# A masked-softmax tile loop: VectorE masks two of twelve exponentials, ScalarE takes over two copies

## The chip, the cores and the metric

The kernel runs on one core of one Trainium2 chip. The metric is the device time of one execution in microseconds (us). A core has five engines that run side by side, each through its own list of instructions in order: TensorE (matmuls and transposes), VectorE, ScalarE, GpSimd and SyncE, which here only moves data. They wait for each other through semaphores.

## The reference

Two layers over x of shape (4, 1024, 128), with a layer normalisation behind each:

```python
def reference(x, ...):
    x = _layernorm(x + attention(x))    # linear attention, 16 heads, a convolution, a GELU network
    x = _layernorm(x + experts(x))
    return x

def experts(x):                          # 8 heads, 32 x 32 = 1024 reachable experts
    xn = _rmsnorm(x, gamma)
    q = (xn @ wq.T).reshape(B, N, 2, HEADS, DIM_KEY).transpose(2, 0, 1, 3, 4)
    sim = jnp.einsum('pbnhd,hkpd->pbnhk', q, keys)
    sx, ix = top_k(sim[0], 16); sy, iy = top_k(sim[1], 16)
    all_scores = (sx[..., :, None] + sy[..., None, :]).reshape(B, N, HEADS, 256)
    scores, pk = top_k(all_scores, 16)
    indices = ...                        # expert of each chosen pair, ix * 32 + iy
    h = jnp.einsum('bnd,bnhkd->bnhk', xn, table_down[indices])
    h = gelu(h) * softmax(scores)
    return jnp.einsum('bnhk,bnhkd->bnd', h, table_up[indices])
```

The kernel gathers no rows. For each token it makes a weight for all 1024 experts: the exponential of an expert's score where that score is at least the token's sixteenth best (its cut, tau), and zero elsewhere; the weights of the eight heads are added up, multiplied with the GELU values of all experts, and multiplied with the table.

## The kernel before

The first stages (attention, the first normalisation, the GELU values of all experts for a group of tokens) are not touched. The change lies in the last stage, the expert pass. Its 4096 tokens make 32 tiles of 128, in two groups of 16; a group's first two and last two tiles are written out, the twelve between are a loop whose body is two tiles. The order of each engine's work is written out by hand: each engine has a function `tile` that lists its steps for one tile, and between the engines there are only counting semaphores.

Six of the eight heads go the long way, "a". A head has 1024 scores, two halves of 512, so a tile has 12 blocks, n = 0 to 11. For each block:

- fill (`a_fill`, L868): TensorE writes the 128x512 scores into one of three banks of PSUM (`ps`, bank n % 3), by a matmul of the turned parts `splitT` (in `att_lo`) with a 0/1 matrix;
- cut (`a_cut`, L1188): ScalarE makes Relu((tau - score) * 2^60) from the bank, a huge number where the score is under the cut (`pen`, bf16);
- penalty (`a_penalty`, L874): TensorE subtracts `pen` from the bank, by a matmul with minus the identity;
- weight (`a_weight`, L1195): ScalarE takes the exponential of the bank (`mexp`), which is zero where the penalty was;
- turn (`a_turn`, L557): TensorE transposes the 512 columns in four matmuls and adds them up over the heads in PSUM. The bank is free for the fill of block n + 3 once the exponential is done.

The other two heads go the way "d": GpSimd multiplies exponentials out (L488) and adds two heads (L497), TensorE fills the scores (L554, 128x512), and VectorE compares and multiplies in one instruction (`d_cut`, L1621).

Meanwhile VectorE finds the cuts of the next tile: `best8` (L1532), `drop8`, `next8`, `pair_sums` (L1549, L1553), `pairs8` (L1562), `pairs_drop8` (L1566, eight replacements), `pairs_next8` (L1571), `cuts` (L1577 to L1597; L1578 makes the differences `gap`). The softmax sum of the next tile goes through three engines: ScalarE's exponential of `gap` (`gap_exp`, L1199), VectorE's sum (`weight_sum`, L1601), ScalarE's logarithm (`log_sum`, L1203), VectorE's biases (L1606, L1607), GpSimd's `shift` (L475, L478), ScalarE's `factors` (L1208). Further steps: `scores` of the tile after the next (TensorE, L554, 128x256; ScalarE copies them out, L1181), `turn_parts` (TensorE transposes the split scores of the next tile into bank 3, half by half) and `parts_out` (VectorE copies bank 3 into `splitT`, L1614, twice a tile), `outputs` (L910) and their moments (L1633), `times_hidden` (L1628).

Where these steps stand in a tile: TensorE's step n is penalty n, then what is tied to n, then fill n + 2, then turn n - 1. ScalarE's step n is cut n, then weight n - 1, then what is tied to n: the scores at 4, the exponential of `gap` at 8, the logarithm at 9, the factors at 11. At its start VectorE does `LOOP_ALIGN` increments of a semaphore that nobody waits for (L1274), which shift its later instructions in its program.

## Time and profile before

| | |
|---|---|
| time, median of 3 runs | 806.45 us (805.45 to 810.17) |
| the profiled execution | 810.97 us, its span 809.2 us |
| TensorE, share of the span with a matmul running | 96% |
| ScalarE | 83% |
| VectorE | 80% |
| GpSimd | 47% |
| mean granted TensorE clock | 0.985 of full speed |

The span runs from the first to the last instruction of the profiled execution; its own time also has what lies around it. Busy shares are averages over stages: the expert pass takes from about 245 us to the end, with the GELU values of the second group in its middle. Instructions of one engine overlap a little in the records, so what one costs its engine is the distance to the next start, not its length. A line like L1195 is a line of the kernel before.

### The profile page before, as it was taken

How to read it: one execution, taken by the hardware profiler on the slowest of the kernel's cores; microseconds unless marked ns; L12 is line 12 of the kernel's file. 1: busy time of each engine (PE TensorE's matmuls, PEld its weight loads, DVE VectorE, ACT ScalarE, POOL GpSimd, SP SyncE). 2: the span in 40 equal slices, each digit the busy share in tenths (PEclk: the TensorE clock that was granted, in tenths of full speed). 3: DMA queues.
4: the chain of work that ended last, by engine and by line, in shares of the span. 5: the costliest groups of instructions: out<-in, count | busy, mean ns of one | idle time of the engine just before them, and what ended most of it. 6: DMA issues, size and time to landing. Idle time of an engine off the chain costs nothing.

```text
span 809.2 us, 18606 instructions
## 1 busy us (share of the span) xinstructions
PE 778.9 (96%) x4525; PEld 609.0 (75%) x4525; DVE 647.8 (80%) x3415; ACT 673.2 (83%) x1173; POOL 380.8 (47%) x450
## 2 busy tenths in 40 slices
PE   7999999899697999999999999989999999999997
PEld 4545567565485888888888888867888888888886
DVE  3888878631977999999999999419999999999982
ACT  3776635454988999999999999799999999999995
POOL 0002143253334656565656657326565656565652
PEclk9999999899798999999999999999999999999999
DMA  6000002000000000000000000000000000000000
GB/s 180 1 0 1 1 0 58 1 0 0 10 8 8 2 21 11 10 10 16 13 10 10 10 19 12 14 1 8 11 12 19 10 10 10 13 16 10 6 12 10
DMA packets 23482, 11.60 MB, mean 14 GB/s; under 512 B 2428, under 2 KB 23312, under 8 KB 23440
## 3 DMA queue, kind: packets, MB, share of 16 engines
q1 hardware_dynamic: 23440, 11.11, 5.0%
q8 instruction: 17, 0.28, 0.1%
q14 instruction: 25, 0.20, 0.1%
HBM read 4.81 MB, written 2.10 MB: 9 GB/s over the span
## 4 chain that ended last, share of the span: by engine, by line
PE 83%; DVE 9%; ACT 4%; issue 2%; POOL 1%; DMA 0%; ACTq 0%; DVEq 0%; POOLq 0%
PE ps L557 27%; PE ps L554 12%; PE ps L868 12%; PE ps L874 10%; PE ps L910 7%; PE ps L781 4%; PE ps L820 2%; PE ps L822 2%; PE ps L821 2%; DVE arena L1339 1%; PE ps L773 1%; PE ps L697 1%; PE ps L774 1%; PE ps L775 1%; ACT arena L1188 1%
## 5 line engine op out<-in xcount | busy, mean ns | idle before, releaser
L557 PE MATMUL ps<-ident,arena 128*128 128x128 f32 x1901 | 289.7, 274 | 5.0 <-DMA arena<-in_x 4.6
L1195 ACT ACTIVATE arena<-ps,arena 128x512 f32<-128x512 f32 x384 | 277.4, 722 | 1.2 <-PE ps L874 1.1
L1188 ACT ACTIVATE arena<-ps,arena 128x512 bf16<-128x512 f32 x384 | 274.9, 716 | 1.9 <-PE ps L868 1.2
L557 PEld LDWEIGHTS ps<-ident,arena 128*128 128x128 f32 x1901 | 238.2, 141 | 44.4 <-issue 7.4
L868 PE MATMUL ps<-sel,att_lo 128*128 128x512 f32 x384 | 191.5, 499 | 1.2 <-ACT arena L1195 0.7
L488 POOL TENSOR_TENSOR arena<-arena 128x512 f32<-128x512 f32 x128 | 131.9, 1053 | 104.8 <-DVE arena L1553 100.4
L874 PE MATMUL ps<-arena,neg_ident 128*128 128x512 bf16 x384 | 146.7, 382 | 7.7 <-ACT arena L1188 7.7
L497 POOL TENSOR_TENSOR arena<-arena 128x512 f32<-128x512 f32 x64 | 82.0, 1280 | 102.9 <-DVE arena L1621 102.9
L1621 DVE SCALAR_TENSOR_TENSOR arena<-ps,arena 128x512 f32<-128x512 f32 x128 | 95.7, 748 | 39.0 <-PE ps L554 37.1
L868 PEld LDWEIGHTS ps<-sel,att_lo 128*128 128x128 f32 x384 | 73.1, 190 | 19.4 <-ACT arena L1195 14.2
L910 PEld LDWEIGHTS ps<-up,arena 128*128 128x128 f32 x512 | 76.2, 191 | 7.4 <-DVE arena L1628 1.0
L910 PE MATMUL ps<-up,arena 128*128 128x128 f32 x512 | 76.8, 274 | 0.8 <-DVE arena L1628 0.8
L554 PE MATMUL ps<-sel,att_lo 128*128 128x512 f32 x128 | 72.4, 566 | 0.0
L1532 DVE MAX8 arena<-arena 128x8 f32<-128x32 f32 x512 | 62.9, 177 | 0.3 <-issue 0.2
L1628 DVE TENSOR_TENSOR arena<-ps,arena 128x512 f32<-128x512 f32 x64 | 43.7, 683 | 16.6 <-PE ps L557 16.4
L1566 DVE MATCH_REPLACE8 arena<-arena 128x66 f32<-128x66 f32 x256 | 50.7, 211 | 0.0
L874 PEld LDWEIGHTS ps<-arena,neg_ident 128*128 128x128 bf16 x384 | 37.6, 98 | 14.6 <-ACT arena L1188 7.2
L1614 DVE CAST att_lo<-ps 128x512 fp32r<-128x512 f32 x64 | 43.9, 685 | 3.2
L467 POOL TENSOR_TENSOR att_hi<-arena,att_hi 128x512 fp32r<-128x512 f32 x32 | 42.0, 1311 | 2.6
L1537 DVE MATCH_REPLACE8 arena<-arena 128x32 f32<-128x32 f32 x256 | 41.7, 176 | 0.0
L554 PE MATMUL ps<-keymat,arena 128*128 128x256 f32 x128 | 39.7, 394 | 1.9 <-DVE arena L1486 1.9
L557 PE MATMUL ps<-ident,att_hi 128*128 128x128 f32 x256 | 38.4, 273 | 0.0
(203 smaller groups left out, 1338.7 us busy)
## 6 DMA issues: line engine op xcount, KB each, us to landing
arena<-in_x SPq DMA_DIRECT2D x4, 512.0 KB, 5.7
arena<-xnT SPq DMA_DIRECT2D x32, 64.0 KB, 1.9
arena<-x2T SPq DMA_DIRECT2D x32, 64.0 KB, 1.8
out<-arena SPq DMA_DIRECT2D x32, 64.0 KB, 1.5
w<-in_W SPq DMA_DIRECT2D x2, 256.0 KB, 5.7
up<-in_table_up SPq DMA_DIRECT2D x1, 512.0 KB, 6.5
arena<-in_table_down SPq DMA_DIRECT2D x1, 512.0 KB, 3.8
arena<-in_ffn_wq SPq DMA_DIRECT2D x1, 512.0 KB, 5.6
```

The source lines that it names most:

```text
L488: g.tensor_tensor(wgt[k].rearrange("p (i j) -> p i j", j=KEYS), euv[:, d, 0, hf * HI:(hf + 1) * HI].unsqueeze(2).broadcast_to([P, HI, KEYS ...
L497: g.tensor_tensor(wgt[hf * ND], wgt[hf * ND], wgt[hf * ND + 1], ALU.add).then_inc(S["d_sum"], 1)
L554: return mm(dst, lhsT, rhs, start=True, stop=True)
L557: return mm(dst, src, idn, is_transpose=True, start=start, stop=stop, skip_group_check=True)
L868: mm(ps[:, n % RING, :], splitT[q][:, h, :], sel[:, hf * HALF:(hf + 1) * HALF], start=True, stop=False, skip_group_check=True).then_inc(S[ ...
L874: mm(ps[:, n % RING, :], neg_ident[:, :], pen[n % 2], start=False, stop=True, skip_group_check=True).then_inc(S["a_acc"], 1)
L910: mm(ps[:, 7, 0:P], ztT[q][:, n, :], up[:, n, :], start=(n == 0), stop=False, skip_group_check=True)
L1188: f(pen[n % 2], ps[:, n % RING, :], ACT.Relu, bias=cutb[q][:, h:h + 1], scale=-BIG).then_inc(S["a_pen"], 1)
L1195: f(mexp[n % 2], ps[:, n % RING, :], ACT.Exp, bias=nbias[q][:, h:h + 1]).then_inc(S["a_exp"], 1)
L1532: ins = v.max(top[q][:, h, s, 0:8], sim[q][:, h, s, :])
L1566: heads(lambda h: v.match_replace(out=cand2[:, h, :], in_to_replace=best[:, h, 0:8], in_values=cand[:, h, :], imm_value=LOWEST))
L1621: v.scalar_tensor_tensor(out=wgt[k], in0=ps[:, 4, :], scalar=tau[q][:, h:h + 1], in1=wgt[k], op0=ALU.is_ge, op1=ALU.mult).then_inc(S["d_cu ...
```

## The change

Blocks 5 and 9 of a tile go another way. Their fill closes the bank at once, ScalarE takes the exponential without a mask into a buffer of its own (`eexp`), and VectorE multiplies it by (score >= tau) from the bank (`e_cut`). So they have no cut on ScalarE and no penalty on TensorE; turn and the fill of block n + 3 wait for VectorE's mask. The two copies `parts_out` inside the tile move from VectorE to ScalarE, each into the place of the weight of a masked block, and VectorE's masks stand where its copies stood. The logarithm moves from ScalarE's step 9 to step 10. The counts of the semaphores follow, and the padding of VectorE's program goes from 35 to 55.

```diff
--- before.py
+++ after.py
@@ -59,13 +59,17 @@
 A_HEADS = (0, 1, 2, 3, 4, 5)
 D_HEADS = (6, 7)
 NA, ND = len(A_HEADS), len(D_HEADS)
+E_BLOCKS = (5, 9)
+C_BLOCKS = tuple(n for n in range(2 * NA) if n not in E_BLOCKS)
+NE, NC = len(E_BLOCKS), len(C_BLOCKS)
 OUT_SLOTS = (5, 7, 8, 9)
 D_SLOTS = (0, 3, 5, 8)
 TURN_SLOTS = (4, 6)
 SCORE_SLOTS = (2, 3)
 BIG = 2.0 ** 60
 BIAS_ROWS = 33
-LOOP_ALIGN = 35
+LOOP_ALIGN = 55
 HB = ((1, 2, 4, 5), (2, 3, 4, 5))
 RING = 3
@@ -257,6 +261,7 @@
         euv = wk(ND * 64).rearrange("p (h s k) -> p h s k", h=ND, s=2)
         pen = [wk(HALF // 2).bitcast(BF16) for _ in range(2)]
         mexp = [wk(HALF) for _ in range(2)]
+        eexp = wk(HALF)
         ztT = [wk(NEXP).rearrange("p (b t) -> p b t", b=EB) for _ in range(2)]
         stats = wk(6)
         mv = wk(2)
...
@@ -859,19 +864,27 @@
                                split[q][:, h, :, :].rearrange("p s k -> p (s k)").bitcast(F32), ident[:, :])
                 ins.then_inc(S["sp_turned"], 1)
+            def free_after(t, n):
+                t, n = (t - 1, n + 2 * NA) if n < 0 else (t, n)
+                if n in E_BLOCKS:
+                    need(pe, S["e_cut"], t * NE + E_BLOCKS.index(n) + 1)
+                else:
+                    need(pe, S["a_exp"], t * NC + C_BLOCKS.index(n) + 1)
             def a_fill(t, q, n):
                 hf, h = n // NA, A_HEADS[n % NA]
                 if n == 0:
                     pe.wait_ge(S["sp_evac"], 2 * t + 1)
-                need(pe, S["a_exp"], t * (2 * NA) + n - RING + 1)
+                free_after(t, n - RING)
                 mm(ps[:, n % RING, :], splitT[q][:, h, :], sel[:, hf * HALF:(hf + 1) * HALF],
-                   start=True, stop=False, skip_group_check=True).then_inc(S["a_fill"], 1)
+                   start=True, stop=n in E_BLOCKS, skip_group_check=True).then_inc(S["a_fill"], 1)
             def a_penalty(t, q, n):
-                pe.wait_ge(S["a_pen"], t * (2 * NA) + n + 1)
-                mm(ps[:, n % RING, :], neg_ident[:, :], pen[n % 2],
+                pe.wait_ge(S["a_pen"], t * NC + C_BLOCKS.index(n) + 1)
+                mm(ps[:, n % RING, :], neg_ident[:, :], pen[C_BLOCKS.index(n) % 2],
                    start=False, stop=True, skip_group_check=True).then_inc(S["a_acc"], 1)
             def sum_up(src, hf, start, stop):
@@ -885,8 +898,13 @@
                 hf = n // NA
                 if n % NA == 0:
                     need(pe, S["ct_used"], 2 * t + hf - 1)
-                pe.wait_ge(S["a_exp"], t * (2 * NA) + n + 1)
-                sum_up(mexp[n % 2], hf, n % NA == 0, False).then_inc(S["a_turned"], 1)
+                if n in E_BLOCKS:
+                    pe.wait_ge(S["e_cut"], t * NE + E_BLOCKS.index(n) + 1)
+                    src = eexp
+                else:
+                    pe.wait_ge(S["a_exp"], t * NC + C_BLOCKS.index(n) + 1)
+                    src = mexp[C_BLOCKS.index(n) % 2]
+                sum_up(src, hf, n % NA == 0, False).then_inc(S["a_turned"], 1)
             def d_fill(t, q, k):
                 hf, h = k // ND, D_HEADS[k % ND]
@@ -914,7 +932,8 @@
             def tile(t, q, first):
                 for n in range(2 * NA):
-                    a_penalty(t, q, n)
+                    if n not in E_BLOCKS:
+                        a_penalty(t, q, n)
                     if n in D_SLOTS:
                         d_fill(t, q, D_SLOTS.index(n))
                     if n == 1 and not first:
@@ -1184,15 +1203,33 @@
                 h = A_HEADS[n % NA]
                 act.wait_ge(S["a_fill"], t * (2 * NA) + n + 1)
-                need(act, S["a_acc"], t * (2 * NA) + n - 1)
-                f(pen[n % 2], ps[:, n % RING, :], ACT.Relu, bias=cutb[q][:, h:h + 1],
+                need(act, S["a_acc"], t * NC + C_BLOCKS.index(n) - 1)
+                f(pen[C_BLOCKS.index(n) % 2], ps[:, n % RING, :], ACT.Relu, bias=cutb[q][:, h:h + 1],
                   scale=-BIG).then_inc(S["a_pen"], 1)
+            def turned_after(t, n):
+                t, n = (t - 1, n + 2 * NA) if n < 0 else (t, n)
+                need(act, S["a_turned"], t * (2 * NA) + n + 1)
+            def e_weight(t, q, n):
+                h, k = A_HEADS[n % NA], E_BLOCKS.index(n)
+                act.wait_ge(S["a_fill"], t * (2 * NA) + n + 1)
+                turned_after(t, E_BLOCKS[k - 1] - (0 if k else 2 * NA))
+                f(eexp, ps[:, n % RING, :], ACT.Exp, bias=nbias[q][:, h:h + 1]).then_inc(S["e_exp"], 1)
+            def parts_out(t, q, part):
+                act.wait_ge(S["sp_turned"], 2 * t + part + 1)
+                need(act, S["a_fill"], 2 * NA * (t - 1))
+                need(act, S["d_fill"], 2 * ND * (t - 1))
+                f(splitT[q][:, 4 * part:4 * part + 4, :].rearrange("p h t -> p (h t)"), ps[:, 3, :],
+                  ACT.Identity).then_inc(S["sp_evac"], 1)
             def a_weight(t, q, n):
-                h = A_HEADS[n % NA]
-                act.wait_ge(S["a_acc"], t * (2 * NA) + n + 1)
-                need(act, S["a_turned"], t * (2 * NA) + n - 1)
-                f(mexp[n % 2], ps[:, n % RING, :], ACT.Exp, bias=nbias[q][:, h:h + 1]).then_inc(S["a_exp"], 1)
+                h, k = A_HEADS[n % NA], C_BLOCKS.index(n)
+                act.wait_ge(S["a_acc"], t * NC + k + 1)
+                turned_after(t, C_BLOCKS[k - 2] - (0 if k >= 2 else 2 * NA))
+                f(mexp[k % 2], ps[:, n % RING, :], ACT.Exp, bias=nbias[q][:, h:h + 1]).then_inc(S["a_exp"], 1)
             def gap_exp(t):
                 act.wait_ge(S["gap_ok"], t + 1)
@@ -1217,8 +1254,14 @@
                     if n == 0:
                         act.wait_ge(S["tau_ok"], t + 1)
                         act.wait_ge(S["bias_ok"], t + 1)
-                    a_cut(t, q, n)
-                    if n:
+                    if n in E_BLOCKS:
+                        e_weight(t, q, n)
+                    else:
+                        a_cut(t, q, n)
+                    if n - 1 in E_BLOCKS:
+                        if comes(t + 1):
+                            parts_out(t + 1, 1 - q, E_BLOCKS.index(n - 1))
+                    elif n:
                         a_weight(t, q, n - 1)
                     elif not first:
                         a_weight(t - 1, 1 - q, 2 * NA - 1)
@@ -1228,7 +1271,7 @@
                         normalise(t - 2, q)
                     if n == 8 and comes(t + 1):
                         gap_exp(t + 1)
-                    if n == 9 and comes(t + 1):
+                    if n == 10 and comes(t + 1):
                         log_sum(t + 1)
                     if n == 11 and comes(t + 1):
                         factors(t + 1)
@@ -1614,6 +1657,13 @@
                 v.tensor_copy(splitT[q][:, 4 * part:4 * part + 4, :].rearrange("p h t -> p (h t)"),
                               ps[:, 3, :]).then_inc(S["sp_evac"], 1)
+            def e_cut(t, q, k):
+                n = E_BLOCKS[k]
+                h = A_HEADS[n % NA]
+                dve.wait_ge(S["e_exp"], t * NE + k + 1)
+                v.scalar_tensor_tensor(out=eexp, in0=ps[:, n % RING, :], scalar=tau[q][:, h:h + 1], in1=eexp,
+                                       op0=ALU.is_ge, op1=ALU.mult).then_inc(S["e_cut"], 1)
             def d_cut(t, q, k):
                 h = D_HEADS[k % ND]
                 dve.wait_ge(S["d_fill"], t * (2 * ND) + k + 1)
@@ -1656,7 +1706,8 @@
                 d_cut(t, q, 1)
                 if more:
                     pairs8(nxt, r)
-                    parts_out(nxt, r, 0)
+                e_cut(t, q, 0)
+                if more:
                     pairs_drop8(nxt, r)
                 d_cut(t, q, 2)
                 if more:
@@ -1665,7 +1716,7 @@
                 d_cut(t, q, 3)
                 if more:
                     weight_sum(nxt, r)
-                    parts_out(nxt, r, 1)
+                e_cut(t, q, 1)
                 if not first:
                     moments(t - 1)
                 if more:
```

The order of ScalarE's instructions in the written-out first tile, from the copy of the scores (step 4) to the exponential of `gap` (step 8), before. In brackets stand the semaphores that an instruction waits for: `a_fill` a fill, `a_acc` a penalty, `a_turned` a turn.

```order
L1181 ACTIVATE arena<-ps 128x512 [waits split_ok,bias_ok,uv_sub,sim_mm]
L1188 ACTIVATE arena<-ps,arena 128x512 [waits a_acc,a_fill]
L1195 ACTIVATE arena<-ps,arena 128x512 [waits a_turned,a_acc]
L1188 ACTIVATE arena<-ps,arena 128x512 [waits a_acc,a_fill]
L1195 ACTIVATE arena<-ps,arena 128x512 [waits a_turned,a_acc]
L1188 ACTIVATE arena<-ps,arena 128x512 [waits a_acc,a_fill]
L1195 ACTIVATE arena<-ps,arena 128x512 [waits a_turned,a_acc]
```

The same place in the changed kernel, where L1200 is the copy of the scores, L1207 the cut, L1232 the weight, L1219 the exponential without a mask and L1225 the copy of the turned parts:

```order
L1200 ACTIVATE arena<-ps 128x512 [waits split_ok,bias_ok,uv_sub,sim_mm]
L1219 ACTIVATE arena<-ps,arena 128x512 [waits a_fill]
L1232 ACTIVATE arena<-ps,arena 128x512 [waits a_turned,a_acc]
L1207 ACTIVATE arena<-ps,arena 128x512 [waits a_acc,a_fill]
L1225 ACTIVATE att_lo<-ps 128x512 [waits sp_turned]
L1207 ACTIVATE arena<-ps,arena 128x512 [waits a_acc,a_fill]
L1232 ACTIVATE arena<-ps,arena 128x512 [waits a_turned,a_acc]
```

The exponential of block 5 stands where its cut stood and waits for the fill alone; where its weight stood there is a copy, which waits for the transposes of the parts.

ScalarE, from the exponential of `gap` (L1236) to the factors (L1245) of the same tile, in the changed kernel; before, the rows were cut 9, weight 8, logarithm, cut 10, weight 9, cut 11, weight 10:

```order
L1236 ACTIVATE arena<-arena 128x120 [waits gap_ok]
L1219 ACTIVATE arena<-ps,arena 128x512 [waits a_turned,a_fill]
L1232 ACTIVATE arena<-ps,arena 128x512 [waits a_turned,a_acc]
L1207 ACTIVATE arena<-ps,arena 128x512 [waits a_acc,a_fill]
L1225 ACTIVATE att_lo<-ps 128x512 [waits sp_turned]
L1240 ACTIVATE arena<-arena 128x8 [waits sum_ok]
L1207 ACTIVATE arena<-ps,arena 128x512 [waits a_acc,a_fill]
L1232 ACTIVATE arena<-ps,arena 128x512 [waits a_turned,a_acc]
L1245 ACTIVATE arena<-arena 128x128 [waits d_wgt,uv_sub]
```

The logarithm (L1240) now stands behind cut 10 and the second copy, two instructions ahead of the factors.

VectorE around the first mask of the same tile, in the changed kernel (L1671 is `d_cut`, L1605 `pairs8`, L1664 the mask, L1609 the replacements, L1614 `pairs_next8`, L1620 and L1621 the start of `cuts`):

```order
L1671 SCALAR_TENSOR_TENSOR arena<-ps,arena 128x512 [waits d_wgt,d_fill]
L1605 MAX arena<-arena 128x8 [waits cand_ok]
L1605 MAX arena<-arena 128x8 x7
L1664 SCALAR_TENSOR_TENSOR arena<-ps,arena 128x512 [waits e_exp]
L1609 MATCH_REPLACE arena<-arena 128x66 [waits dve_step]
L1609 MATCH_REPLACE arena<-arena 128x66 x7
L1671 SCALAR_TENSOR_TENSOR arena<-ps,arena 128x512 [waits d_wgt,d_fill]
L1614 MAX arena<-arena 128x8 [waits dve_step]
L1614 MAX arena<-arena 128x8 x7
L1620 TENSOR_TENSOR arena<-arena 128x8 [waits dve_step]
L1621 TENSOR_TENSOR arena<-arena 128x120
```

Before, the fourth row was the cast of `parts_out` with a wait for `sp_turned`; the others are the same, so the wait for ScalarE's exponential (`e_exp`) is the one that is new on VectorE.

## Rows read from the trace of the kernel before

**Rows 1.** Busy time by engine in a stretch of ten tiles
```profile
core 0: us, PE busy (x) PEld busy (x) DVE busy (x) ACT busy (x) POOL busy (x), PEclk, DMA share, GB/s
293.00:457.00 164.00, 164.00 (x1128) 139.94 (x1127) 153.24 (x999) 157.21 (x289) 98.28 (x120) 1.00 0.04 12
```

**Rows 2.** The waits in the same stretch (PEld is TensorE's weight load)
```profile
engine line waited for: us in total, times, longest us
...
ACT arena L1203 <- DVE arena L1601: 5.7, 10, 0.8
PEld ps L868 <- ACT arena L1195: 4.1, 20, 0.4
DVE arena L1621 <- PE ps L554: 3.2, 10, 0.5
...
PEld ps L554 <- issue: 0.9, 5, 0.2
```

**Rows 3.** The chain of waits, one tile: start us, us, what
```profile
...
396.12 0.33 PE ps L868
...
397.40 0.40 PE ps L868
...
401.78 0.23 PE ps L868
...
403.77 0.22 PE ps L874
...
409.56 0.22 PE ps L874
```

**Rows 4.** The timeline of ScalarE, one tile, and the gap exponential at a loop's end
```profile
start us, us, engine line op out<-in xcount [idle before <-releaser]
...
402.01 0.71 ACT L1181 ACTIVATE arena<-ps 128x512 f32<-128x512 f32 x1
402.49 0.81 ACT L1188 ACTIVATE arena<-ps,arena 128x512 bf16<-128x512 f32 x1
...
407.69 0.30 ACT L1199 ACTIVATE arena<-arena 128x120 f32<-128x120 f32 x1
407.89 0.67 ACT L1188 ACTIVATE arena<-ps,arena 128x512 bf16<-128x512 f32 x1
408.46 0.68 ACT L1195 ACTIVATE arena<-ps,arena 128x512 f32<-128x512 f32 x1
409.64 0.21 ACT L1203 ACTIVATE arena<-arena 128x8 f32<-128x8 f32 x1 [0.50 <-DVE arena L1601]
...
412.08 0.32 ACT L1208 ACTIVATE arena<-arena 128x128 f32<-128x128 f32 x1
...
490.67 0.30 ACT L1199 ACTIVATE arena<-arena 128x120 f32<-128x120 f32 x1 [1.03 <-DVE arena L1578]
```

**Rows 5.** The timeline of VectorE in the same tile
```profile
...
402.05 1.12 DVE L1562 MAX8 arena<-arena 128x8 f32<-128x66 f32 x8
403.30 0.69 DVE L1614 CAST att_lo<-ps 128x512 fp32r<-128x512 f32 x1
...
405.48 0.74 DVE L1621 SCALAR_TENSOR_TENSOR arena<-ps,arena 128x512 f32<-128x512 f32 x1
...
407.38 0.28 DVE L1578 TENSOR_TENSOR arena<-arena 128x120 f32<-128x120 f32 x1
...
409.52 0.68 DVE L1614 CAST att_lo<-ps 128x512 fp32r<-128x512 f32 x1
410.37 0.30 DVE L1633 BATCH_NORM_STATS2 arena<-ps 128x6 f32<-128x128 f32 x1 [0.16 <-PE ps L557]
410.58 0.22 DVE L1606 TENSOR_TENSOR arena<-arena 128x8 f32<-128x8 f32 x1
```

**Rows 6.** The timeline of GpSimd in the same tile
```profile
...
411.22 0.30 POOL L478 TENSOR_TENSOR arena<-arena 128x64 f32<-128x64 f32 x1
```

**Rows 7.** The timeline of VectorE at the start of the run
```profile
...
4.21 0.23 DVE L1278 TENSOR_SCALAR centre<-ident 128x128 f32<-128x128 f32 x1 [4.21 <-issue]
...
6.58 0.55 DVE L1284 TENSOR_REDUCE wsum<-wsq 128x3 f32<-128x384 f32 x1 [1.55 <-DMA wsq<-in_squares]
```

**Rows 8.** DMA queues: packets, MB, share; 320 to 480 us, then 484 to 515
```profile
...
q1 hardware_dynamic: 3888, 1.77, 3.8%
...
q14 instruction: 4, 0.03, 0.3%
```

More of the change, by code:

```diff
@@ L296, in program @@
             "xn_in0", "xn_in1", "x2_in0", "x2_in1", "sim_mm", "sim_evac", "split_ok", "sp_turned", "sp_evac", "tau_ok", "gap_ok", "gap_exp",
-            "sum_ok", "ln_ok", "bias_ok", "uv_sub", "uv_exp", "a_fill", "a_pen", "a_acc", "a_exp", "a_turned",
+            "sum_ok", "ln_ok", "bias_ok", "uv_sub", "uv_exp", "a_fill", "a_pen", "a_acc", "a_exp", "e_exp", "e_cut", "a_turned",
             "d_fill", "d_wgt", "d_cut", "d_sum", "d_turned", "ct_used", "out_mm", "var_ok", "rstd_step", "rstd_ok",
```

## The prediction

> **What bounds the kernel now.** I read the stretches by engine first, to see who is full; then the chain of waits, to see whose time sets the end; then the waits; then one tile row by row on ScalarE and VectorE.
>
> The pass over the 32 tiles fills two thirds of the run. In 164 us of it [rows 1] TensorE is busy for all 164.00, ScalarE for 157.21, VectorE for 153.24; the granted clock is 1.00, the 2.4 GHz level. Ten tiles pass there (ten waits of the logarithm [rows 2]), so a tile takes 16.4 us. All three engines are near full, so an edit pays only as far as the engine next to the bound makes room.
>
> In the chain of waits every piece of the tile is a TensorE piece [rows 3]. A piece lasts from one issue to the next, so it is what an instruction costs the path: 0.22 us for a penalty matmul (L874), 0.23 for a fill (L868). In one place of each tile a fill costs 0.40, and in some the fill before it 0.33: 0.17 and 0.10 of waiting inside TensorE's own chain. The waits say for whom: the weight load of L868 stands for the exponential L1195, 20 times in ten tiles, 4.1 us; 0.9 us more is the scores' issue [rows 2]. So TensorE works some 16.1 us of each 16.4 and waits some 0.3, nearly all of it for ScalarE.
>
> Why ScalarE is late at that place is in its rows [rows 4]. Back to back it starts a masking pass or an exponential every 0.57 us (407.89 to 408.46). At block 9 it could take the logarithm at 408.46 + 0.57 = 409.03, and starts it at 409.64, after waiting for VectorE's sum (L1601): 5.7 us in ten tiles [rows 2]. What follows it is late by as much, up to the exponential that frees the bank of the fill at 0.40.
>
> **The change, part by part, for one tile.**
>
> *Two penalties go from TensorE* (blocks 5 and 9). Each is a piece of the chain, 0.22 at 403.77 and at 409.56 [rows 3]; transposes, outputs and fills behind them are the same. 2 x 0.22 = 0.44 us leave TensorE's work.
>
> *ScalarE: two masking passes out, two copies in.* An instruction of the copies' form, a 128x512 bank of PSUM to SBUF without a pointer bias, holds ScalarE 0.48 us (402.01 to 402.49), a masking pass 0.57 [rows 4]. So 2 x 0.09 = 0.18 us less. Their input, the turned parts, lay ready for VectorE's cast at 403.30 [rows 5]; ScalarE comes to the copy a block later, and for the second there are four blocks.
>
> *VectorE: two casts out, two masks in.* A cast is 0.69, an instruction like the new mask (L1621, a bank compared and multiplied) 0.74 [rows 5]: 2 x 0.05 to 0.06 = 0.11 us more. VectorE waits 3.2 us in ten tiles for TensorE's fills of its own heads [rows 2], 0.3 a tile, so it carries that. At the old cast's place it is free at 402.05 + 1.12 = 403.17 [rows 5], and block 5's masking pass, in whose place the exponential comes, starts at 402.49 and lasts 0.81, to 403.30 [rows 4]. So the mask starts where the cast started. The second comes at 409.52, long after an exponential at 407.89. TensorE needs the masked blocks about a block later than that, so nobody waits for them.
>
> *The logarithm one block later.* VectorE's sum is there before 409.64. In the new order ScalarE comes to the logarithm after the exponential of 9, the weight of 8, the masking pass of 10 and a copy: 407.89 + 3 x 0.57 + 0.48 = 410.08. The wait of 0.5 to 0.6 us goes. Late next are the factors (L1208): biases, then GpSimd's two subtractions, which end at 411.22 + 0.30 = 411.52 [rows 6] because VectorE reaches the biases at 410.58 [rows 5], logarithm or not. From the start of the gap's exponential at 407.69, ScalarE now needs 4.39 us to the factors (412.08). Afterwards: 0.20 + 5 x 0.57 + 0.48 + 0.21 = 3.74, so 0.65 sooner, at 411.43; there it may wait 0.1 for GpSimd. Late next is also the gap's exponential itself: VectorE's differences (L1578) end at 407.38 + 0.28 = 407.66, just ahead of ScalarE's start at 407.69 [rows 4, 5]. ScalarE already comes early there, and will come earlier and wait longer. So its gain counts from that place on: 0.65, less 0.06 for the longer mask ahead of the differences, less 0.1 at the factors, 0.49; without the last, 0.59. TensorE reaches its late fill 0.44 sooner and wanted 0.17 to 0.27 more already. So 0.05 to 0.15 of its waiting goes. VectorE waits 0.16 us for TensorE's outputs just ahead of the biases [rows 5], and those come sooner, so the wait at the factors should be small: I take 0.13, with 0 and 0.27 as the bounds.
>
> *More padding on VectorE at the start* (55 for 35 increments). Its first instruction is at 4.21 us now, and at the old rate 20 increments are at most 4.21 x 20 / 35 = 2.4 us; it then stands idle 1.55 us for the weights [rows 7]. So at most 0.9 us, once. I take 0, as most of it lies in that idle time.
>
> *Loops.* ScalarE's loop body of two tiles grows by some twenty register and wait instructions. They stand ahead of instructions that wait or run 0.5 us, so I take 0. But whether a loop stays loaded is a question of its own. In 160 us of looping only the data queue moves packets; around the loop's end instruction packets do move, and there the gap's exponential, for which VectorE's differences are else just ready, waits 1.03 us for them [rows 4, 8]. The Trainium skill (Runtime: NRT & Kernel Launch, Instruction fetch mechanics) says that a taken branch whose target lies outside the two loaded pages has to fetch it before going on. By that rule a longer loop could begin to pay at each turn; the trace shows none paying now, and no run yet a longer one.
>
> *Sum.* 0.44 + 0.13 = 0.57 us a tile, x 32 = 18.2 us. The profiled execution took 810.97 us, 4.5 above the median of the runs, 806.45; 810.97 - 18.2 = 792.8, 2.2% less, and by the same share the median becomes **788 us**. With the bounds of TensorE's waiting, 0.44 to 0.71 a tile, it is 14.1 to 22.7 us: 784 to 792.
>
> **Rivals.**
>
> *ScalarE sets the pace.* TensorE's 0.44 turns into waiting, since ScalarE moves its wait from the logarithm to the gap's exponential and gains nothing but its own 0.18. For it: ScalarE stands there already, and VectorE's row to it gets longer. Against: from that place on its row is 0.65 shorter, and TensorE needs 0.44 of that. 32 x 0.18 = 5.8 us: 805.2, as a median 801.
>
> *The loop no longer stays loaded.* Twelve loop turns (two groups of 16 tiles, six turns each) at 1.03 us give back 12.4 us: 788 + 12 = 800. No instruction packet moves in the loops now [rows 8], which speaks against it.
>
> *VectorE is held at the first mask.* This is the slower one. The mask waits for an exponential of the same tile where the cast waited for transposes; behind it stand the eight replacements, a cut and the differences on which ScalarE's next wait hangs. If the exponential of block 5 comes x later than VectorE, all of that moves by x, and ScalarE and TensorE after it: the tile gains 0.57 - x. It decides from x = 0.82 us on (0.57 + 8.1/32); with 1.0 it is 32 x 0.43 = 14 us more, 820. For it: now they meet with 0.1 us to spare. Against: nothing ahead of block 5 on ScalarE gets longer.
>
> **Numbers.** Forecast 0.64, ScalarE's pace 0.18, loops 0.07, VectorE held 0.11. The predicted time is the forecast's, 788. About 1%, 8 us, is what a measurement of this kernel can tell from no change: faster ends at 798.4. Faster: the forecast, and ScalarE's pace where a part of the 0.44 stays (0.04), 0.68; same 0.21, the rest of the first two rivals; slower 0.11. The range reaches from 782 (0.75 a tile, all waiting gone) to 803, which takes in the first two rivals and leaves out the slower one.
>
> **What would show it.** Right: a tile of 15.8 to 16.0 us; no idle time before the logarithm and more before the gap's exponential; fills near 0.23 in the chain, and L868's successor waiting less than 0.3 us a tile; copies every 0.48 to 0.5 us; masks of 0.74 without idle time before them. Wrong: a tile over 16.2 us with TensorE waiting for exponentials or for a copy; idle time before the first mask; instruction packets in the middle of a group. If TensorE still makes up the whole chain but the tile is no shorter than 16.2, its pieces got longer, and my count of what a penalty costs is the step that failed.

## The result, and the profile after

The changed kernel took **798.87 us** (median of 4 runs, 798.33 to 800.38), against 806.3 us of the kernel before on the same chip: a ratio of 0.990, 95% interval 0.9872 to 0.9928. The prediction was 788 with a range of 782 to 803. The time lies in the range, but only because the range was drawn wide enough to take in two rivals: the gain is 7.4 us where 18.2 were forecast. The direction was right, the size was not.

How long a tile takes is read best from an instruction that every tile has once. The gap's exponential starts eleven times in these rows, so ten tiles lie between the first start and the last. Kernel before, then changed kernel, first group of 16 tiles (line, engine, operation, count: shortest, median, longest in ns, first and last start in us):

```profile
L1199 ACT ACTIVATE arena<-arena x11: 302/303/303, 292.5 to 457.0; 128x120 f32<-128x120 f32 x11
```

```profile
L1236 ACT ACTIVATE arena<-arena x11: 302/303/304, 287.0 to 449.0; 128x120 f32<-128x120 f32 x11
```

164.5 / 10 = 16.45 us became 162.0 / 10 = 16.20. In the second group the same rows give 16.41 and 16.29. The mean of both is 16.43 before and 16.25 after (16.245): 0.19 us a tile, where 0.57 was forecast. (The two profiled executions differ by 12.0 us of span. The gap's exponential of the first tile starts at 244.8 us in one and at 240.7 in the other, so 4.1 of the 12.0 lie ahead of the pass that was changed, and belong to those executions.)

The mean hides that the tiles are of two kinds. In the first group the changed kernel's tiles last 16.00 and 16.40 us in turn. The 16.40 ones are those in which ScalarE's two-tile loop turns back. The place in question in one of each, as ScalarE's timeline shows it: first a tile of 16.00, then one of 16.40.

```profile
start us, us, engine line op out<-in xcount [idle before <-releaser]
...
387.39 0.69 ACT L1232 ACTIVATE arena<-ps,arena 128x512 f32<-128x512 f32 x1
388.17 0.31 ACT L1245 ACTIVATE arena<-arena 128x128 f32<-128x128 f32 x1
388.41 0.69 ACT L1207 ACTIVATE arena<-ps,arena 128x512 bf16<-128x512 f32 x1
...
400.19 0.30 ACT L1236 ACTIVATE arena<-arena 128x120 f32<-128x120 f32 x1 [0.38 <-DVE arena L1621]
...
403.25 0.71 ACT L1232 ACTIVATE arena<-ps,arena 128x512 f32<-128x512 f32 x1
404.18 0.31 ACT L1245 ACTIVATE arena<-arena 128x128 f32<-128x128 f32 x1 [0.21 <-POOL arena L483]
404.81 0.69 ACT L1207 ACTIVATE arena<-ps,arena 128x512 bf16<-128x512 f32 x1 [0.32 <-PE ps L881]
```

L1245 are the factors, L1207 behind them is the next tile's first masking pass. In the first tile it starts 0.24 us behind the factors, in the second 0.63 us. Between the two stands the end of the loop. The profile puts the idle time down to a fill (L881), but its own block was filled long before: by the first of these two fills, done at 403.88; the second, which ended last, is that of the block after it. (In turn_moved, below, the pass starts at 403.75, while such a fill still runs.)

```profile
403.40 0.48 PE L881 MATMUL ps<-sel,att_lo 128*128 128x512 f32 x1
...
404.18 0.58 PE L881 MATMUL ps<-sel,att_lo 128*128 128x512 f32 x1
```

Before the change the factors waited for nothing at such a turn (412.08 in [rows 4]), and the masking pass came 0.20 us behind them:

```profile
412.28 0.70 ACT L1188 ACTIVATE arena<-ps,arena 128x512 bf16<-128x512 f32 x1
```

Now the factors wait, because GpSimd's second subtraction ends only at 403.77 + 0.29 = 404.06:

```profile
403.77 0.29 POOL L483 TENSOR_TENSOR arena<-arena 128x64 f32<-128x64 f32 x1
```

TensorE waits for what is late there. The chain of waits at that place (start, length, what):

```profile
404.53 0.24 PE ps L881
404.78 0.03 issue
404.81 0.70 ACT arena L1207
405.50 0.05 issue
405.55 0.39 PE ps L887
```

Here a ScalarE instruction stands in the chain of a tile, where [rows 3] had TensorE pieces alone. The waits of ten tiles answer to [rows 2]:

```profile
engine line waited for: us in total, times, longest us
...
DVE arena L1671 <- PE ps L559: 3.9, 9, 0.7
ACT arena L1236 <- DVE arena L1621: 3.1, 10, 0.4
PEld ps L887 <- ACT arena L1207: 2.9, 5, 0.6
PEld ps L881 <- ACT arena L1232: 2.2, 11, 0.2
...
PE ps L887 <- ACT arena L1207: 1.8, 5, 0.4
```

The logarithm (L1240) is gone from the list, where it had 5.7 us [rows 2]. New is the penalty's wait for a masking pass, five times in ten tiles: once per turn. The gap's exponential waits 0.3 us a tile for VectorE's differences (L1621).

### The profile page after: what moved, and what is told of

Read it like the earlier page. It is cut to its first block, busy times and chain, and to the rows that moved or that the text cites. A ratio compares the mean times of both kernels' runs of the same rounds, so it can differ in the third digit from the quotient of the medians.

```text
span 797.2 us, 18537 instructions
## 1 busy us (share of the span) xinstructions
PE 759.9 (95%) x4397; PEld 598.2 (75%) x4461; DVE 652.7 (82%) x3417; ACT 665.7 (84%) x1171; POOL 379.8 (48%) x450
## 4 chain that ended last, share of the span: by engine, by line
PE 63%; DVE 17%; issue 10%; ACT 5%; POOL 4%; DMA 0%; ACTq 0%; DVEq 0%; POOLq 0%
PE ps L562 19%; PE ps L559 10%; PE ps L881 8%; PE ps L887 5%; PE ps L928 5%; PE ps L786 4%; PE ps L825 2%; PE ps L827 2%; PE ps L826 2%; POOL arena L502 2%; DVE arena L1609 2%; ACT arena L1207 1%; DVE arena L1382 1%; DVE arena L1614 1%; DVE arena L1605 1%
## 5 line engine op out<-in xcount | busy, mean ns | idle before, releaser
L1207 ACT ACTIVATE arena<-ps,arena 128x512 bf16<-128x512 f32 x320 | 227.0, 710 | 5.3 <-PE ps L881 5.0
L1232 ACT ACTIVATE arena<-ps,arena 128x512 f32<-128x512 f32 x320 | 226.8, 709 | 1.3 <-PE ps L887 1.0
L881 PE MATMUL ps<-sel,att_lo 128*128 128x512 f32 x384 | 194.0, 506 | 3.6 <-ACT arena L1232 3.1
L1671 DVE SCALAR_TENSOR_TENSOR arena<-ps,arena 128x512 f32<-128x512 f32 x128 | 95.8, 749 | 39.9 <-PE ps L559 36.7
L887 PE MATMUL ps<-arena,neg_ident 128*128 128x512 bf16 x256 | 98.2, 384 | 4.5 <-ACT arena L1207 4.4
L881 PEld LDWEIGHTS ps<-sel,att_lo 128*128 128x128 f32 x384 | 73.4, 191 | 17.5 <-ACT arena L1232 13.6
L928 PEld LDWEIGHTS ps<-up,arena 128*128 128x128 f32 x512 | 73.8, 191 | 5.6 <-DVE arena L1678 1.0
L1609 DVE MATCH_REPLACE8 arena<-arena 128x66 f32<-128x66 f32 x256 | 50.8, 212 | 0.0
L1664 DVE SCALAR_TENSOR_TENSOR arena<-ps,arena 128x512 f32<-128x512 f32 x64 | 47.7, 745 | 2.9 <-ACT arena L1219 1.1
L887 PEld LDWEIGHTS ps<-arena,neg_ident 128*128 128x128 bf16 x320 | 31.4, 98 | 18.1 <-ACT arena L1207 11.7
L1219 ACT ACTIVATE arena<-ps,arena 128x512 f32<-128x512 f32 x64 | 44.8, 700 | 0.0
L1580 DVE MATCH_REPLACE8 arena<-arena 128x32 f32<-128x32 f32 x256 | 41.6, 176 | 0.0
```

What stands on the lines that cost most here:

```text
L881: mm(ps[:, n % RING, :], splitT[q][:, h, :], sel[:, hf * HALF:(hf + 1) * HALF], start=True, stop=n in E_BLOCKS, skip_group_check=True).the ...
L887: mm(ps[:, n % RING, :], neg_ident[:, :], pen[C_BLOCKS.index(n) % 2], start=False, stop=True, skip_group_check=True).then_inc(S["a_acc"], 1)
L928: mm(ps[:, 7, 0:P], ztT[q][:, n, :], up[:, n, :], start=(n == 0), stop=False, skip_group_check=True)
L1207: f(pen[C_BLOCKS.index(n) % 2], ps[:, n % RING, :], ACT.Relu, bias=cutb[q][:, h:h + 1], scale=-BIG).then_inc(S["a_pen"], 1)
L1232: f(mexp[k % 2], ps[:, n % RING, :], ACT.Exp, bias=nbias[q][:, h:h + 1]).then_inc(S["a_exp"], 1)
L1609: heads(lambda h: v.match_replace(out=cand2[:, h, :], in_to_replace=best[:, h, 0:8], in_values=cand[:, h, :], imm_value=LOWEST))
```

## The experiments

The reading so far is theory A: the factors' wait, and the loop's turn right behind it, are what ate the gain. Rivals: VectorE's row sets the pace (B), or the longer loop is fetched anew at a turn (C). For every run the table has the tile from the same row of the gap's exponential, (last start - first start) / 10 in each group. Times are medians, ratios to the kernel before on the same chip with their 95% interval.

| kernel | us | ratio | tile, group 1 and 2 |
|---|---|---|---|
| before | 806.3 to 808.0 | 1 | 16.45, 16.41 |
| changed | 798.87 | 0.990 (0.9872 to 0.9928) | 16.20, 16.29 |
| turn_moved | 794.82 | 0.9848 (0.9813 to 0.9882) | 16.00, 16.09 |
| factors_behind_cut | 791.63 | 0.9805 (0.9772 to 0.9837) | 15.87, 15.87 |
| factors_behind_weight | 792.36 | 0.9813 (0.9778 to 0.9848) | 15.90, 15.90 |
| before_turn_moved | 807.34 | 0.9994 (0.9974 to 1.0014) | 16.45, 16.41 |
| log_only | 802.31 | 0.9929 (0.9903 to 0.9956) | 16.26, 16.27 |
| log_back | 807.39 | 0.999 (0.997 to 1.001) | 16.38, 16.46 |
| no_penalties | 806.89 | 0.9999 (0.997 to 1.0027) | 16.45, 16.41 |
| log_factors | 802.85 | 0.9936 (0.9909 to 0.9964) | 16.28, 16.28 |
| log_factors_no_penalties | 790.67 | 0.9804 (0.9772 to 0.9835) | 15.86, 15.86 |
| short_masks | 787.55 | 0.9742 (0.9715 to 0.977) | 15.87, 15.87 |
| one_mask | 817.64 | 1.013 (1.0099 to 1.016) | 16.24, then turns of 20 |
| one_mask_padded | 802.57 | 0.9941 (0.9918 to 0.9963) | 16.23, 16.24 |
| align35 | 817.01 | 1.0111 (1.0072 to 1.015) | 16.26, 17.89 |
| before_align15 | 819.6 | 1.016 (1.0129 to 1.0191) | 16.39, 17.79 |

### Where the gain went: the turn and the factors

**turn_moved.** The loop of ScalarE is cut at another place of the tile; the order of the instructions is the same.

```
+TURN_AT = 3
     ...
-            def tile(t, q, first, second=False):
-                for n in range(2 * NA):
+            def tile(t, q, first, second=False, steps=range(2 * NA)):
+                for n in steps:
     ...
+                head, tail = range(TURN_AT), range(TURN_AT, 2 * NA)
+                tile(t0 + 2, 0, False, steps=head)
                 with act.Fori(t0 // 2 + 1, (t0 + TG) // 2 - 1) as i:
-                    for p in range(2):
-                        tile(i * 2 + p, p, False)
-                for p in range(2):
-                    tile(t0 + TG - 2 + p, p, False)
+                    tile(i * 2, 0, False, steps=tail)
+                    tile(i * 2 + 1, 1, False)
+                    tile(i * 2 + 2, 0, False, steps=head)
+                tile(t0 + TG - 2, 0, False, steps=tail)
+                tile(t0 + TG - 1, 1, False)
```

> The changed kernel with one edit: ScalarE's two-tile loop closes between block 2 and block 3 of a tile and no longer behind the factors at a tile's end; the order of its instructions is the same. Theory A (in the changed kernel the factors wait for GpSimd, ScalarE's loop turn stands right behind that wait, and the first masking pass of the next tile therefore starts some 0.4 us late in every second tile): the tiles with the turn fall from 16.40 and 16.53 us to about 16.0, twelve turns x 0.40 to 0.53 = 5 to 6.5 us, so 792.5 to 794. Theory B (VectorE's differences, for which the gap's exponential waits, set the pace of every second tile): the tile periods stay and the time is 799 within 1. Theory C (the longer loop is fetched anew at a turn): the late tile moves with the turn and the time stays at 799.

It took 794.82 us, 4.0 less than the changed kernel. In the first group every tile now takes 16.00 us. ScalarE's timeline at the same place:

```profile
402.59 0.71 ACT L1233 ACTIVATE arena<-ps,arena 128x512 f32<-128x512 f32 x1
403.51 0.31 ACT L1246 ACTIVATE arena<-arena 128x128 f32<-128x128 f32 x1 [0.20 <-POOL arena L484]
403.75 0.69 ACT L1208 ACTIVATE arena<-ps,arena 128x512 bf16<-128x512 f32 x1
```

The factors wait as long as they did (0.20), but the masking pass follows them by 0.24, not 0.63. So the exposed turn was 0.39 us of ScalarE's time, and 0.40 us of the tile in which it stood. Theory A's 0.4 us is confirmed. C falls, since no tile of the first group is late at the turn's new place. Against B: in this run, too, the gap's exponential waits 3.1 us in ten tiles for VectorE, and the tile is shorter all the same:

```profile
ACT arena L1237 <- DVE arena L1625: 3.1, 10, 0.4
```

The time is 0.8 us over the upper end of what A expected; the second group's tiles with the factors' longest waits kept 0.13 us (16.13).

**before_turn_moved.** The same cut of the loop in the kernel before.

> The kernel before with one edit: ScalarE's two-tile loop closes between block 2 and block 3 of a tile. In the kernel before, the branch runs while an exponential runs, and the factors wait for nothing. Theory A (a loop turn costs only where it stands behind a wait): no change, 806 to 808. Rival (a turn of ScalarE costs some 0.4 us wherever it is, and the new place of it in the changed kernel was only a better one by chance): 800 to 804 or 810 and more.

807.34 us, no change. So in the kernel before a turn of ScalarE costs nothing, in either place; in the changed kernel it cost where it stood behind a wait that was not yet met.

**factors_behind_cut.** The wait itself is taken out of the way: the factors come one masking pass later, when GpSimd is done.

```
                         a_cut(t, q, n)
+                    if n == 0 and not (isinstance(t, int) and t == 0):
+                        factors(t)
     ...
-                    if n == 11 and comes(t + 1):
-                        factors(t + 1)
```

> The changed kernel with one edit: the factors of the next tile come behind that tile's first masking pass, 0.57 us later, so that ScalarE waits for GpSimd nowhere ahead of its loop turn. Theory A (loop turn exposed behind the factors' wait): the wait of 0.1 to 0.2 us at the factors and the 0.4 to 0.5 at the turn both go, 792 to 794. Theory B (VectorE's row sets the pace): 799 within 1, or up to 3 us more, since VectorE's first cut of a tile gets its products 0.5 us later. Theory C (the loop is fetched anew): 799.

791.63 us, just under what A expected. A tile takes 15.87 us on average:

```profile
L1236 ACT ACTIVATE arena<-arena x11: 303/303/303, 287.6 to 446.3; 128x120 f32<-128x120 f32 x11
```

and ScalarE goes through the place without idle time:

```profile
401.80 0.71 ACT L1232 ACTIVATE arena<-ps,arena 128x512 f32<-128x512 f32 x1
402.55 0.69 ACT L1207 ACTIVATE arena<-ps,arena 128x512 bf16<-128x512 f32 x1
403.13 0.30 ACT L1245 ACTIVATE arena<-arena 128x128 f32<-128x128 f32 x1
403.33 0.68 ACT L1232 ACTIVATE arena<-ps,arena 128x512 f32<-128x512 f32 x1
```

From 16.25 (16.245) over 16.05 (16.045) to 15.87, means of both groups: the turn was worth 0.20 us a tile, the factors' wait another 0.18 (0.175). Together that is the whole of what the prediction had too much in a tile, to 0.01 us. 16.43 - 0.57 = 15.86 is the forecast's tile, and this kernel has it.

**factors_behind_weight.** One step later still, behind the last exponential of the tile before.

> The changed kernel with the factors of the next tile one step later still: behind the last exponential of the tile before, 0.57 us later than behind the first masking pass. Theory G (with the waits out of ScalarE's way TensorE's work is the bound, and of its remaining waits the largest, 0.28 us a tile at a fill, is for just that exponential): it gains up to 0.2 us a tile on the factors behind the cut, 785 to 791. Rival (GpSimd's products then reach VectorE's first cut of the tile too late): 793 to 800.

792.36 us, the same as one step earlier, and between the two ranges that were expected. Both things that were expected happened, and cancel. TensorE's wait for that exponential fell from 2.9 to 1.6 us in ten tiles. In its place VectorE's first cut waits for GpSimd's products and TensorE's penalty for a masking pass:

```profile
DVE arena L1671 <- POOL arena L493: 3.9, 10, 0.4
...
PEld ps L887 <- ACT arena L1207: 2.1, 10, 0.2
...
PEld ps L881 <- ACT arena L1232: 1.6, 10, 0.2
```

### What each part is worth: the ring through the logarithm

**log_only.** The kernel before with the logarithm at block 10 (`n == 9` becomes `n == 10`).

> The kernel before with one edit: the logarithm one block later. The masks, copies and penalties stay as before. By the prediction's sum the logarithm's wait of 0.57 us a tile would give TensorE back 0.13 us a tile: 802, with 797 and 806 as ends. Theory A: TensorE's work is not changed, and the factors begin to wait for GpSimd ahead of the loop turn: between 806 (the wait is worth nothing to TensorE) and 811 (twelve turns of 0.4 us exposed). Theory B: 806.

802.31 us: 0.17 us a tile, where the sum had 0.13 (bounds 0 and 0.27). That is close to the forecast of that term, and theory A, which held the wait to be worth nothing to TensorE, missed. TensorE's weight loads of the fills wait 1.2 us in ten tiles for exponentials, not 4.1, which is the way the sum took. But the closeness is in part luck: 0.17 is the mean of tiles of 16.07 and 16.42 us, and in the longer ones the loop turns, which the sum had at nothing. The factors (L1208) come there 0.59 us behind the exponential, where 0.57 is back to back, and the masking pass 0.41 behind them, not 0.20:

```profile
405.07 0.69 ACT L1195 ACTIVATE arena<-ps,arena 128x512 f32<-128x512 f32 x1
405.66 0.30 ACT L1208 ACTIVATE arena<-arena 128x128 f32<-128x128 f32 x1
406.07 0.69 ACT L1188 ACTIVATE arena<-ps,arena 128x512 bf16<-128x512 f32 x1
```

**log_back.** The changed kernel with the logarithm back at block 9.

> The changed kernel with one edit: the logarithm back at block 9, where it was. By the prediction's sum it waits again for VectorE's sum and TensorE loses 0.13 us a tile: 803. Theory A: the wait moves from the factors back to the logarithm, five blocks ahead of the turn, and ScalarE passes the turn while an instruction runs: the tiles with the turn get shorter by up to 0.4 us and the others stay or lose up to 0.13, so 794 to 799. Theory B: 799.

807.39 us, nothing left of the gain, and no theory had expected that: the sum said 803, A said 799 or less. Masks, copies and the two missing penalties are worth nothing while the logarithm waits.

**no_penalties** asks the same of the penalties alone: the kernel before, blocks 5 and 9 without their penalty matmul (the fills of these blocks close the bank, and the counts of the semaphores follow).

```
+NO_PENALTY = (5, 9)
     ...
             def a_penalty(t, q, n):
+                if n in NO_PENALTY:
+                    return
```

> The kernel before without the penalty matmuls of blocks 5 and 9 (these two blocks then stay unmasked: part of the work is left out); ScalarE and VectorE do all that they did. By the first term of the prediction's sum (TensorE's pieces are the path, so 0.44 us a tile goes): 793. Theory F (TensorE, VectorE and ScalarE wait for one another in a ring that runs through the logarithm's wait, so work taken from TensorE alone turns into waiting): 804 to 807.

806.89 us: TensorE has 0.44 us a tile less to do and the tile is as long as before. Where the work went is in the waits of ten tiles:

```profile
PEld ps L870 <- ACT arena L1199: 6.4, 23, 0.4
ACT arena L1207 <- DVE arena L1605: 5.7, 10, 0.8
DVE arena L1625 <- PE ps L556: 5.4, 10, 0.6
...
PEld ps L878 <- ACT arena L1192: 2.7, 10, 0.5
```

TensorE's fills wait 6.4 us for exponentials where they waited 4.1 [rows 2], and its penalties 2.7 us for masking passes. There was no such wait of the penalties before. That is 2.3 + 2.7 = 5.0 us more in ten tiles, and covers the 4.4 us of the missing work. The logarithm (L1207 here) waits its 5.7 us as before. VectorE waits for TensorE's fill, ScalarE's logarithm for VectorE's sum, TensorE for ScalarE's exponentials. In this ring every engine waits for the next, and work taken from one of them becomes waiting. The kernel before was bound by the ring, although TensorE showed 164.00 us busy of 164.

**log_factors** takes the two waits out of the kernel before (logarithm at block 10, factors behind the cut), with all penalties. **log_factors_no_penalties** also leaves out the two penalties.

> The kernel before with the logarithm one block later and the factors behind the next tile's first masking pass; masks, copies and penalties stay as before. Theory D (with these two waits gone, TensorE's own work is the bound, and the two penalties are still in it): every tile at about 16.05 us, so 12 x 0.36 less than with the logarithm alone, 797 to 799, and the masks and copies are worth the 5 to 7 us from there to 791.6. Theory E (the waits were everything, the penalties nothing): 791 to 793.

> The kernel before with the logarithm one block later, the factors behind the next tile's first masking pass, and without the penalty matmuls of blocks 5 and 9 (these two blocks stay unmasked: part of the work is left out). Theory D (TensorE's work is the bound once the two waits are gone): 0.44 us a tile less than the same kernel with its penalties, as far as VectorE with 15.3 us of work a tile lets it: 15.65 to 15.8 us a tile, 784 to 790. Theory E (penalties are worth nothing): the same as with its penalties.

802.85 and 790.67 us. Their tiles:

```profile
L1199 ACT ACTIVATE arena<-arena x11: 302/303/303, 289.0 to 451.8; 128x120 f32<-128x120 f32 x11
```

```profile
L1203 ACT ACTIVATE arena<-arena x11: 302/303/305, 286.4 to 445.0; 128x120 f32<-128x120 f32 x11
```

16.28 - 15.86 = 0.42 us for two penalties: with the waits gone the term of 0.44 is right, and theory E (penalties worth nothing) falls. Theory D's absolute numbers were too low for both, since I had taken 16.05 from the shorter of two alternating tiles of log_only; their mean is 16.26. Moving the factors gained nothing over log_only. I read it so that with all penalties TensorE's own work, some 16.27 us, covers the turn; no run here shows that.

### Which engine is the bound at 15.87

**short_masks.** factors_behind_cut with VectorE's two masks cut to 64 of 512 columns.

```
-    v.scalar_tensor_tensor(out=eexp, in0=ps[:, n % RING, :], ..., in1=eexp, ...)
+    v.scalar_tensor_tensor(out=eexp[:, 0:64], in0=ps[:, n % RING, 0:64], ..., in1=eexp[:, 0:64], ...)
```

> The kernel with the factors behind the first masking pass, and VectorE's two masks cut to 64 of 512 columns (the rest of blocks 5 and 9 stays unmasked: part of the work is left out), so that VectorE has about 1.1 us less work a tile. Theory G (TensorE's work is the bound at 15.87 us a tile): 790 to 792, as with the whole masks, 791.6. Rival (VectorE with 15.6 us of work in 15.87 is the bound): 783 to 787, where TensorE's waits of 0.3 to 0.4 us a tile are gone.

VectorE is busy 147.32 us of 160 instead of 155.99, the gap's exponential no longer waits for it (3.2 us in ten tiles with the whole masks), and the tile stays at 15.87 us. So VectorE does not set it:

```profile
290.00:450.00 160.00, 159.17 (x1102) 138.52 (x1121) 147.32 (x1012) 157.50 (x294) 98.38 (x121) 1.00 0.04 13
```

Nor does ScalarE's work set it: log_factors_no_penalties has two masking passes where this kernel has two copies, 0.18 us a tile more for ScalarE, and its tile is 15.86. What moved the tile is TensorE's work, by 0.42 us for two penalties. But TensorE is not full either: its fills still wait 2.9 us in ten tiles for exponentials.

The time, 787.55 us, is nevertheless 4 us lower, which G did not expect. The execution that was profiled shows less of it, as it took 792.35 us where the other six took 786.05 to 787.75: its first gap exponential starts at 245.1 us, in factors_behind_cut at 241.7, and from there to the end it is 2.9 us shorter. 1.4 of them lie in the last two tiles of the first group, which are outside the loop (15.89 and 16.28 us where factors_behind_cut has 16.82 and 16.74); the rest I cannot place.

**one_mask** and **one_mask_padded.** factors_behind_cut with `E_BLOCKS = (9,)`: block 5 gets its masking pass and its penalty back, both copies stay on ScalarE. The second has 85 increments ahead of VectorE's program, not 55.

> The kernel with the factors behind the first masking pass, and only block 9 masked by VectorE; block 5 gets its masking pass and its penalty back, and both copies stay on ScalarE. VectorE has 0.74 us less work a tile, TensorE 0.22 more, ScalarE 0.57 more. Theory G (TensorE's work is the bound): 0.2 us a tile more than with two masks, 797 to 799. Rival (VectorE is the bound): 785 to 791.

> The kernel with the factors behind the first masking pass and one mask (block 9), now with 85 increments ahead of VectorE's program in place of 55. Without that, its VectorE stood still 4.5 us at every loop turn of the second group and the run said nothing of the bound. Theory G (TensorE's work, with one penalty more, is the bound): the tiles of both groups near 16.07 to 16.24 us, 797 to 804. Rival (VectorE is the bound, and it has 0.74 us less): under 791.6. Theory C (padding does not matter, the standing still has another cause): 817 again.

The first ran into what the next section shows and told nothing of the bound. The second took 802.57 us, 16.23 us a tile: VectorE has 0.74 us less, and the tile is 0.36 longer, so VectorE is again not the bound. Between TensorE and ScalarE this run does not decide, as ScalarE has 0.57 us more. Of the 0.36, some 0.21 would be the penalty's; the rest agrees with a wait of TensorE for ScalarE's copies, which come one exponential later now:

```profile
PEld ps L563 <- ACT att_lo L1226: 3.3, 10, 0.4
```

### The padding ahead of VectorE's program

**align35.** The changed kernel with `LOOP_ALIGN = 35`, as before the change.

> The changed kernel with 35 increments ahead of VectorE's program in place of 55, as before the change. By the prediction's sum the padding costs nothing: 799 within 1.5; if it cost what its own rate says, up to 0.9 us less. Theory C (where a loop lies in the program decides whether it stays loaded): 803 to 811, from VectorE's loop beginning 20 instructions sooner.

817.01 us, 18.1 more than with 55 (17 by the two ratios), and 1.1% slower than the kernel before. In the first group little happens (16.26 us a tile, 16.20 with 55). In the second, VectorE stands still at every turn of its loop (L1580 is the first step of its tile), 23.7 / 5 = 4.7 us a turn. Its timeline at one of them, its waits in ten tiles, and the queue that brings instructions, in the same 180 us:

```profile
635.16 0.09 DVE L1580 MATCH_VALUE_LOAD arena<-arena 128x8 f32 x1 [3.03 <-issue]
...
637.26 0.09 DVE L1580 MATCH_VALUE_LOAD arena<-arena 128x8 f32 x1 [1.20 <-issue]
```

```profile
DVE arena L1580 <- issue: 23.7, 15, 3.4
```

```profile
q14 instruction: 25, 0.20, 0.4%
```

The changed kernel as it was given has 2 packets on that queue in the ten tiles of its second group, and no such wait:

```profile
q14 instruction: 2, 0.02, 0.0%
```

**before_align15.** The kernel before with 15 increments in place of 35.

> The kernel before with 15 increments ahead of VectorE's program in place of 35 and nothing else. Theory C (where a loop of VectorE begins decides whether its turn has to fetch instructions, whatever the change): in the second group VectorE stands still 3 to 4.5 us at each turn and instruction packets move there, 822 to 832. Rival (it is the changed kernel's longer loops): no change, 805 to 808.

819.6 us, 12.5 us more than the kernel before. It has the same cliff, 20 increments from where it stood. The time is 2.4 us under what theory C expected, because the tile with a turn grew by 2.6 to 3.0 us and not by more than 3:

```profile
DVE arena L1537 <- issue: 18.1, 15, 2.5
```

```profile
q14 instruction: 26, 0.21, 0.4%
```

So it is the loop's place in the program that decides, with this change and without it. The Trainium skill (Runtime: NRT & Kernel Launch, Instruction fetch mechanics) says that a taken branch whose target is outside the two loaded pages must wait until the target is fetched. The traces agree, at 3.0 + 1.2 us of idle time at the turn shown and some 25 packets in ten tiles (five turns).

## Why the prediction was wrong in size

- **The failing step: the way from the gap's exponential to the next tile.** The sum put the factors' wait for GpSimd at "0.1" and ScalarE's loop at "0". GpSimd ended where it was expected: 3.83 us behind the gap's exponential in the forecast, 404.06 - 400.19 = 3.87 in the trace. ScalarE was to be there after 3.74. It was there after 403.25 + 0.57 - 400.19 = 3.63, as the logarithm held it 0.10 (402.58 to 402.68) and not the 0.21 of its length, and could start only after 404.18 - 400.19 = 3.99. So the wait with its release is 0.36, and 388.17 - 387.39 - 0.57 = 0.21 in the shorter tile, not 0.1. It is on the path, at 0.18 us a tile (turn_moved to factors_behind_cut). And the loop's branch and register instructions stand not "ahead of instructions that wait" but behind one that does, so nothing hides them: 0.39 us a turn, 0.20 a tile. 0.18 + 0.20 = 0.38, and 0.57 - 0.38 = 0.19, which is what was measured.
- **The factor of 32.** With the forecast's tile, factors_behind_cut is from the first gap exponential to the end (809.2 - 244.8) - (790.0 - 241.7) = 16.1 us shorter than the kernel before, not 18.2, so the tiles outside the loops gained less.
- **The penalties, 0.44 us a tile.** Their size is right, 0.42 once the waits are gone, and the reason for their being worth it was not. The prediction took the chain's TensorE pieces for the bound and the two edits for addable. The penalties alone bring 0 (no_penalties), with masks and copies 0 (log_back), the logarithm alone 0.17, and penalties with logarithm and factors 0.57.
- **The logarithm's wait.** It went, and what it gave alone was 0.17 where 0.13 stood, in part by luck (log_only).
- **Copies, masks, VectorE's load.** A copy holds ScalarE 0.47 us (402.11 to the logarithm's start at 402.58 in its timeline) and the masks take 745 ns on average, as taken. VectorE's extra 0.11 us a tile is carried: with less work for it the tile got no shorter (short_masks). The rival in which it is held at the first mask fell. The group of the masks on the page of the changed kernel (busy us, mean ns, idle before them and for whom) has 2.9 us of idle time in 64 masks:

```profile
L1664 DVE SCALAR_TENSOR_TENSOR arena<-ps,arena 128x512 f32<-128x512 f32 x64 | 47.7, 745 | 2.9 <-ACT arena L1219 1.1
```

- **ScalarE sets the pace (rival, 801).** Its time came close, by luck. It put the lost gain into the wait at the gap's exponential. That wait did arise, 3.1 us in ten tiles where [rows 2] had none, but it does not set the tile: it is 3.2 us with 15.87 us a tile, and where it is gone (short_masks) the tile is 15.87 too.
- **The loop no longer loaded (rival, 800).** No instruction packet more than before moved (25 on the queue q14 in the whole run, before and after), so it did not occur here. As a mechanism it is real, on VectorE, at 3.0 to 3.6 us more per turn where 1.03 was taken, and what prevented it was the padding that the sum dismissed as 0. With the change made but for this number, the kernel would have been slower, at 817, by a way that no case of the prediction had: its one slower rival put 820 down to the mask.

What stays open: why the second group's turn tile stays 0.13 us longer in turn_moved (its factors wait longer because VectorE's fourth cut starts late: there 0.22 us or more behind the instruction ahead of it, at 653.31 for one, and 0.09 to 0.11 in the loops' other tiles; what holds the cut is not shown), and the rest of short_masks' 4 us.

## What to carry to other kernels

Here a loop's turn cost nothing while its engine had an instruction running, and up to 0.39 us behind a wait that was not yet met: look at what the last instruction of the body waits for, and close the loop where the engine waits for nothing. Before adding gains of two edits, find out whether the engines wait in a ring; taking work from the engine that looked full gave nothing here until the ring's wait was cut, and then the terms added up as counted. When a change alters the number of instructions ahead of or in a loop, compare the instruction queue's packets during the loop, since a shift of 20 instructions was worth 12 to 18 us here.

## What the runs showed of the hardware

- A ScalarE loop turn behind an instruction that waits cost 0.39 us (0.63 us from factors to masking pass, 0.24 without it), and nothing where the factors did not wait (0.20 at a turn of the kernel before). The Trainium skill (Advanced Engine Details and Errata, Control Flow Timing) has about 108 ns for a compare-and-branch. The measured 0.39 us is that of the whole turn, and the measurement decides what a turn is worth.
- TensorE's busy share did not tell a bound: 164.00 of 164 us in a kernel in which 0.44 us a tile less of its work changed nothing.
- A loop of VectorE that began 20 instructions sooner in its program waited 4.2 us at a turn (3.03 + 1.20) while instruction packets moved, in one of its two groups only.
